# A two-stage kernel: rows gathered raw and normalised afterwards, W2 stationary in seven units

### What is the reference?

```python
def reference(x, ctx, Wq, bq, Wk, bk, Wv, bv, Wg, W1, b1, W2, b2):
    q = layernorm(x) @ Wq + bq
    k, v = ctx @ Wk + bk, ctx @ Wv + bv
    x = x + softmax(q @ k.T / sqrt(256)) @ v
    xf = layernorm(x)                            # T = 4096 rows of 256
    gates = softmax(xf @ Wg.T)                   # 8 experts
    topw, topi = top_k(gates, 2)                 # the first 1075 tokens of an expert, first choices first
    h = gelu(xf_of_slot @ W1[e] + b1[e])         # 256 -> 1024
    y = h @ W2[e] + b2[e]                        # 1024 -> 256
    return x + sum_k topw[k] * y[k]              # 0 for tokens over the capacity
```

### What was edited?

The rows stored for the gather are no longer normalised. `x1` becomes a ring of eight pairs whose rows carry, beside the 256 numbers and 8 gates, the reciprocal standard deviation and the shift; `rows` is gone, and the store reads `x1`. ScalarE normalises each gathered tile in part 3 before TensorE transposes it. The two choices are made on the unnormalised logits; only the exponentials take the logits scaled by the reciprocal deviation. Part 1 has two steps fewer, and the order behind its last step is another. The seven idle matmuls on zeros at the end of a step become four ahead of the wait for the transposed probabilities. In the third unit of the first seven experts `down_across` holds 128 columns of W2 stationary and moves 308 tokens; the result is copied by ScalarE and transposed back, six transposes, and its three bias additions and scalings come at the end of the step. GpSimd issues the three gathers of a unit ahead of its three additions.

```diff
     EW = E + 1
+    RW = ROW + 8
     XR = 8
-    STEPS = PAIRS + 6
-    RR = 6
-    X1 = 4
+    STEPS = PAIRS + 4
+    X1 = 8
...
-rows_dram = nc.dram_tensor("rows_scratch", (T + P, ROW), F32).ap()
+rows_dram = nc.dram_tensor("rows_scratch", (T + P, RW), F32).ap()
...
 ps_up, ps_turn, ps_y = bank[0:3], bank[3:5], bank[5:8]
+ps_back = (ps_y[2], ps_turn[1], ps_turn[0])
...
 ident = sb("ident", [P, P])
-zeros = sb("zeros", [P, ROW])
+zeros = sb("zeros", [P, RW])
...
-    batch, rest = divmod(s - lag - 5, 2)
+    batch, rest = divmod(s - lag - 4, 2)
...
-    chunk, rest = divmod(s - 10 - lag, CH // 2)
+    chunk, rest = divmod(s - 8 - lag, CH // 2)
     return chunk if rest == 0 and 0 <= chunk < CHUNKS - 1 else None
-def stored(p):
-    return rows_stored[p % RR // 2], 16 * (p // RR + 1)
...
     return (UT - 1) * P + tile_rows(u, UT - 1)
+def is_across(u, last):
+    return u % UE == UE - 1 and not (last and u == BODY - 1)
...
         sp.wait_ge(rows_gated, batch)
-        first = 2 * (batch - 1) % RR
-        sp.dma_start(rows_batches[batch - 1], rows[:, first:first + 2].rearrange("p n t d -> p (n t) d")).then_inc(rows_stored[first // 2], 16)
+        sp.wait_ge(shift2_made, 2 * batch)
+        first = 2 * (batch - 1) % X1
+        sp.dma_start(rows_batches[batch - 1], x1[:, first:first + 2].rearrange("p n t d -> p (n t) d")).then_inc(rows_stored[first // 2], 16)
...
             pool.wait_ge(ssq2_made, p + 1)
-            pool.wait_ge(rows1_made, p)
...
             pool.wait_ge(var2_made, p + 1)
-            pool.tensor_tensor(rstd2[:, r], var2[:, r], minus_half[:], ALU.pow).then_inc(rstd2_made, 1)
+            pool.tensor_tensor(x1[:, p % X1, :, XW], var2[:, r], minus_half[:], ALU.pow).then_inc(rstd2_made, 1)
             pool.wait_ge(rstd2_made, p + 1)
-            pool.tensor_tensor(shift2[:, r], nmean2[:, r], rstd2[:, r], ALU.mult).then_inc(shift2_made, 1)
-            pool.wait_ge(shift2_made, p + 1)
...
-            pool.wait_ge(*stored(p))
-            pool.tensor_scalar(rows[:, p % RR, 0], x1[:, p % X1, 0, 0:ROW], rstd2[:, r, 0:1], shift2[:, r, 0:1], ALU.mult, ALU.add).then_inc(rows0_made, 1)
+            pool.tensor_tensor(x1[:, p % X1, :, ROW], nmean2[:, r], x1[:, p % X1, :, XW], ALU.mult).then_inc(shift2_made, 1)
+        if batch_due(s, 0) is not None:
+            scale_logits(batch_due(s, 0))
+    def scale_logits(batch):
+        first, cut = 2 * (batch - 1) % X1, slice(4 * (batch - 1), 4 * batch)
+        pool.wait_ge(gsub_made, batch)
+        pool.wait_ge(rstd2_made, 2 * batch)
+        pool.tensor_tensor(glog[:, cut].rearrange("p (n t) e -> p n t e", t=2), gsub[:, cut].rearrange("p (n t) e -> p n t e", t=2),
+                           x1[:, first:first + 2, :, XW:XW + 1].to_broadcast([P, 2, 2, E]), ALU.mult).then_inc(glog_made, 1)
...
         step1(s)
+    scale_logits(TILES // 4)
...
             unit_tokens(it, u + 3)
+            for j in range(UT):
+                gather(it, u + 3, j)
         for j in range(UT):
-            if more:
-                gather(it, u + 3, j)
...
-        act.wait_ge(gsub_made, batch)
+        act.wait_ge(glog_made, batch)
         cut = slice(4 * (batch - 1), 4 * batch)
-        act.activation(gexp[:, cut], gsub[:, cut], ACT.Exp).then_inc(gexp_made, 1)
+        act.activation(gexp[:, cut], glog[:, cut], ACT.Exp).then_inc(gexp_made, 1)
...
             act.activation(squares2[:, p % 2], x1[:, p % X1, 1, 0:D], ACT.Square, scale=float(D) ** -0.5, bias=x1[:, p % X1, 1, ROW:XW], accum_out=mv2[:, p % 2, 1, 1:2]).then_inc(ssq2_made, 1)
-        if due(s, 5):
-            p = s - 5
-            act.wait_ge(shift2_made, p + 1)
-            act.wait_ge(*stored(p))
-            act.activation(rows[:, p % RR, 1], x1[:, p % X1, 1, 0:ROW], ACT.Identity, scale=rstd2[:, p % 2, 1:2], bias=shift2[:, p % 2, 1:2]).then_inc(rows1_made, 1)
-        if batch_due(s, 0) is not None:
-            gate_exp(batch_due(s, 0))
+        if batch_due(s, 1) is not None:
+            gate_exp(batch_due(s, 1))
...
         step1(s)
+    copy_counts(CHUNKS - 1)
     token_rows(CHUNKS - 2, 1)
-    copy_counts(CHUNKS - 1)
+    gate_exp(TILES // 4)
...
     act.activation(trash_gelu[:], b1T[:, 0:1], ACT.Gelu).then_inc(gelu_loaded, 1)
+    def normalise(it, u, j):
+        ring, m = u % 3, tile_rows(u, j)
+        act.wait_ge(rows_in[ring], 16 * UT * (2 * it + u // 3 + (ring > 0)))
+        act.sem_inc(act_waits, 1)
+        act.activation(gathered[0:m, ring, j, 0:D], gathered[0:m, ring, j, 0:D], ACT.Identity, scale=gathered[0:m, ring, j, XW:XW + 1], bias=gathered[0:m, ring, j, ROW:XW]).then_inc(rows_normed, 1)
...
+    for j in range(UT):
+        act.wait_ge(first_in[j], 16)
+        act.activation(gathered[:, 0, j, 0:D], gathered[:, 0, j, 0:D], ACT.Identity, scale=gathered[:, 0, j, XW:XW + 1], bias=gathered[:, 0, j, ROW:XW]).then_inc(rows_normed, 1)
...
         gelu(0, 0, c)
+        if c < UT:
+            normalise(0, 1, c)
+    def copy_across(it, u, half):
+        e, N = 2 * it + u // UE, unit_cols(u)
+        act.wait_ge(yT_made, KD * e + half + 1)
+        act.copy(yT[:, half, 0:N], ps_y[half][:, 0:N]).then_inc(yT_copied, 1)
...
             for j in range(UT):
+                if u + 2 < BODY:
+                    normalise(it, u + 2, j)
...
             return
+        if is_across(u, last):
+            for c in range(HC):
+                gelu(it, u + 1, c)
+                if 0 < c <= UT:
+                    normalise(it, u + 2, c - 1)
+                if c == 4:
+                    copy_across(it, u, 0)
+                if c == 5:
+                    input_high(it, u + 2)
+                if c == 6:
+                    copy_across(it, u, 1)
+            for j in range(UT):
+                scale(it, u, j)
+            return
...
                 gelu(it, u + 1, c)
+            if 0 < c <= UT and (not last or u + 2 < BODY):
+                normalise(it, u + 2, c - 1)
...
         then(dve.tensor_tensor(hot[:, c0:c1, 0], starts, wide(first), ALU.is_equal), meanwhile)
-        then(dve.scalar_tensor_tensor(out=by_row(rest, c0, c1), in0=hot[:, c0:c1, 0].rearrange("p c t e -> p c (t e)"), scalar=-2.0, in1=by_row(gexp, c0, c1), op0=ALU.mult, op1=ALU.add))
+        then(dve.scalar_tensor_tensor(out=by_row(rest, c0, c1), in0=hot[:, c0:c1, 0].rearrange("p c t e -> p c (t e)"), scalar=-3.0e38, in1=by_row(gsub, c0, c1), op0=ALU.mult, op1=ALU.add))
...
-        first = 2 * (batch - 1) % RR
+        first = 2 * (batch - 1) % X1
         dve.wait_ge(ginv_made, batch)
+        dve.wait_ge(glog_made, batch)
         inv = ginv[:, batch % 2].rearrange("p (t o) -> p t o", o=1).to_broadcast([P, 4, E])
-        dve.tensor_tensor(rows[:, first:first + 2, :, D:ROW].rearrange("p n t e -> p (n t) e"), gexp[:, 4 * (batch - 1):4 * batch], inv, ALU.mult).then_inc(rows_gated, 1)
+        dve.tensor_tensor(x1[:, first:first + 2, :, D:ROW].rearrange("p n t e -> p (n t) e"), gexp[:, 4 * (batch - 1):4 * batch], inv, ALU.mult).then_inc(rows_gated, 1)
     def gate_logits(batch):
-        first = 2 * (batch - 1) % RR
-        return rows[:, first:first + 2, :, D:ROW].rearrange("p n t e -> p (n t) e")
+        first = 2 * (batch - 1) % X1
+        return x1[:, first:first + 2, :, D:ROW].rearrange("p n t e -> p (n t) e")
+    def statistics(p):
+        dve.wait_ge(x1_made, p + 1)
+        dve.bn_stats(stat2[:, p % 2, 0], x1[:, p % X1, 0, 0:D]).then_inc(stats2_made, 1)
+    def aggregate(p):
+        dve.wait_ge(stats2_made, p + 1)
+        if p > 1:
+            dve.wait_ge(var2_made, p - 1)
+        dve.bn_aggr(mv2[:, p % 2, 0], stat2[:, p % 2, 0]).then_inc(mv2_made, 1)
...
             dve.wait_ge(x1_stored[p % X1], 16 * (p // X1 + 1))
-            if p >= X1:
-                dve.wait_ge(rows0_made, p - X1 + 2)
-                dve.wait_ge(rows1_made, p - X1 + 2)
+            dve.wait_ge(rows_stored[p % X1 // 2], 16 * (p // X1 + 1))
             for t in range(2):
-                ins = dve.scalar_tensor_tensor(out=x1[:, p % X1, t], in0=ps_att[t][:, 0:XW], scalar=pinv[:, r, t:t + 1],
+                ins = dve.scalar_tensor_tensor(out=x1[:, p % X1, t, 0:XW], in0=ps_att[t][:, 0:XW], scalar=pinv[:, r, t:t + 1],
...
             ins.then_inc(scores_read, 1)
-        if due(s, 4):
-            p = s - 4
-            dve.wait_ge(x1_made, p + 1)
-            dve.bn_stats(stat2[:, p % 2, 0], x1[:, p % X1, 0, 0:D]).then_inc(stats2_made, 1)
+        if due(s, 4) and s < STEPS - 1:
+            statistics(s - 4)
...
             dve.tensor_reduce(nmax[:, p % 2], score[:, p % 2], AX.X, ALU.max, negate=True).then_inc(score_scaled, 1)
-        batch, gated = batch_due(s, 0), batch_due(s, 1)
+        batch, gated = batch_due(s, 0), batch_due(s, 2)
...
-            dve.wait_ge(rows0_made, 2 * batch + 1)
-            dve.wait_ge(rows1_made, 2 * batch + 1)
+            dve.wait_ge(x1_made, 2 * batch)
...
             gate_sum(gated)
-        if due(s, 4):
-            p = s - 4
-            dve.wait_ge(stats2_made, p + 1)
```

(130 more changed lines are left out.)

### What did one profiled run look like?

One profiled execution on the slowest core, in us unless ns is written; L12 is line 12 of the kernel. 1 busy time (PEld: TensorE's weight loads), 2 busy tenths in 40 slices (PEclk: granted clock), 3 DMA queues, 4 the chain that ended last, 5 costly groups with the idle time before them and its releaser, 6 DMA issues. The chain is left out here.

```text
span 541.7 us, 11283 instructions
## 1 busy us (share of the span) xinstructions
PE 507.6 (94%) x3575; PEld 480.0 (89%) x3577; DVE 315.8 (58%) x880; ACT 256.4 (47%) x629; POOL 267.8 (49%) x308
## 2 busy tenths in 40 slices
PE   6999875999999999999999999999999999999990
PEld 5877643599999999999999999999999999999990
DVE  6578867846655565556655555664666456653440
ACT  3789976234453454344444434453444435433230
POOL 8367644071454545446454564455455446553332
PEclk9999985599999999999999999999999999999997
DMA  7746333153534345324522542246243423222221
GB/s 214 242 146 210 104 132 120 40 147 116 122 71 101 59 118 120 52 45 120 134 43 34 136 118 44 44 126 136 38 86 82 125 40 50 51 41 27 31 27 18
DMA packets 41788, 50.27 MB, mean 93 GB/s; under 512 B 6167, under 2 KB 37495, under 8 KB 41743
## 3 DMA queue, kind: packets, MB, share of 16 engines
q0 software_dynamic: 14944, 18.05, 20.1%
q1 hardware_dynamic: 25439, 31.18, 18.0%
q10 hardware_dynamic: 1360, 0.53, 0.4%
HBM read 32.14 MB, written 17.59 MB: 92 GB/s over the span
## 5 line engine op out<-in xcount | busy, mean ns | idle before, releaser
L538 POOL DMA_INDIRECT out_dram<-y_out,unit_token x72 | 124.8, 1734 | 187.3 <-ACT y_out L695 91.7
L682 ACT ACTIVATE h_f<-bank,b1T 128x384 f32<-128x384 f32 (+1 forms) x192 | 105.7, 555 | 128.4 <-PE bank L1314 121.7
L1050 DVE CAST h_hi<-h_f 128x384 fp32r<-128x384 f32 (+1 forms) x192 | 69.7, 363 | 163.0 <-ACT h_f L682 160.4
L1331 PE MATMUL bank<-w_hi,h_hi 128*128 128x256 f32 (+1 forms) x576 | 164.4, 285 | 0.1
L1333 PE MATMUL bank<-w_hi,h_lo 128*128 128x256 f32 (+1 forms) x576 | 162.3, 282 | 0.0
L1332 PE MATMUL bank<-w_lo,h_hi 128*128 128x256 f32 (+1 forms) x576 | 162.2, 282 | 0.0
L1310 PE MATMUL bank<-in_hi,w_hi 128*128 128x384 f32 (+1 forms) x384 | 125.5, 327 | 0.1
L1314 PE MATMUL bank<-in_lo,w_hi 128*128 128x384 f32 (+1 forms) x384 | 125.3, 326 | 0.0
L1311 PE MATMUL bank<-in_hi,w_lo 128*128 128x384 f32 (+1 forms) x384 | 125.2, 326 | 0.0
L1332 PEld LDWEIGHTS bank<-w_lo,h_hi 128*128 128x128 f32 (+1 forms) x576 | 104.7, 182 | 0.7
L1331 PEld LDWEIGHTS bank<-w_hi,h_hi 128*128 128x128 f32 (+1 forms) x576 | 104.5, 181 | 0.8 <-DVE h_lo L1055 0.3
(11 more groups left out here) (164 smaller groups left out, 548.9 us busy)
## 6 DMA issues: line engine op xcount, KB each, us to landing
w_raw<-in_L_ffn_W_dram SPq DMA_DIRECT2D x16, 1024.0 KB, 6.3
rows_scratch<-rows SPq DMA_DIRECT2D x8, 528.0 KB
out_dram<-x SPq DMA_DIRECT2D x16, 256.0 KB
x_sb<-in_x_dram SPq DMA_DIRECT2D x15, 256.0 KB, 3.3
out_dram<-y_out,unit_token POOLq DMA_INDIRECT x72, 4.1
b_wide<-in_L_ffn_b_dram SPq DMA_DIRECT2D x8, 128.0 KB, 3.2
gathered<-rows_scratch,unit_token POOLq DMA_INDIRECT x63, 2.9
wq_sb<-in_L_xattn_Wq_dram ACTq DMA_DIRECT2D x1, 256.0 KB, 4.0
```

What stands on the lines that cost most here:

```text
L538: pool.indirect_dma_start(out[:, :], bass.IndirectOffsetOnAxis(ap=unit_token[0:n_rows, u, j:j + 1], axis=0), y_out[0:n_rows, j, :], None, ...
L682: act.activation(h_f32[:, chunk % 3, 0:N], ps_up[chunk % 3][:, 0:N], ACT.Gelu, bias=cols(b1T, HC * e + c, 1)).then_inc(gelu_made, 1)
L1050: dve.tensor_copy(h_hi[u % 2][:, c, 0:N], h_f32[:, chunk % 3, 0:N]).then_inc(h_hi_made, 1)
L1331: pe.matmul(to, hi, w2_hi[par][:, c, :], start=(c == 0), stop=False)
```

### What were the times without the change?

| what | value |
|---|---|
| median of 3 runs | 543.73 us (543.59 to 543.74) |
| the profiled execution's own time / its span | 543.47 us / 541.7 us |
| busy share of the span | PE 94%, DVE 58%, ACT 47%, POOL 49% |
| 40 to 60 us (part 1): busy of 20 us | PE 17.15, DVE 15.89, ACT 18.85, POOL 15.04 |
| 60 to 80 us (part 1): busy of 20 us | PE 15.97, DVE 15.42, ACT 15.49, POOL 11.59; granted clock 0.93 |
| 80 to 104 us (end of part 1): busy of 24 us | PE 16.52, DVE 19.89, ACT 13.63, POOL 5.74; granted clock 0.50 |
| 140 to 480 us (part 3): busy of 340 us | PE 340.0, DVE 196.8, ACT 152.0, POOL 175.2; granted clock 1.00 |
| issue to landing, median | addition to the output 4.1 us, gather 2.9 us |
| gather on GpSimd | 1.0 us of the engine |
| six transposes of a unit in part 3 | 0.82 us |
| last four additions to the output start at | 520.01, 525.37, 530.00, 534.67 us |

### What was expected?

It took ScalarE's steps and VectorE's serial tail to bound part 1, and TensorE part 3, with GpSimd's additions almost as long. Terms -4 - 5 + 1 - 0.5, or 8 to 9 us of 543.7, gave 535.5 us, range 528 to 542.

### Did it help?

Change in run time: +2.5%.

The changed kernel takes 557.06 us (median of 4 runs, 556.53 to 559.1) against 543.74 us of the kernel before on the same chip, a ratio of 1.0248 with a 95% interval of 1.0219 to 1.0276: 13.3 us slower, where 8 us faster were forecast. The profiled execution took 557.04 us, its span is 555.0 us.

The account below looks back on a forecast made before the run.

Parts of the forecast that it names:

- the steps: Part 1: normalisation leaves ScalarE, 0.60 us a step, and GpSimd loses one too; about 4 us gained over the steps.
- the serial tail: End of part 1, VectorE: choosing on raw logits shortens the chain ahead of the last choice by about 5 us.
- the first normalisation: Start of part 3: the first gathered tile must be normalised before its transpose, giving 1 us back.
- Its last term: Part 3 as a whole: taken as worth nothing or 1 us, entered in the sum as -0.5 us.
- The gain of the across matmuls: Part 3, TensorE: down matmuls fall from 8.6 to 6.8 us; 0.8 us a unit net, 5 to 6 us for seven.
- the allowance: Part 3, across units: perhaps 0.4 us of waiting a unit, set against the gain of the down matmuls.
- GpSimd's round: Part 3: three gathers in a row make a unit 16.5 to 17 us, as much as TensorE then needs.
- The step that failed: End of part 3: last across unit adds at its end; twelve additions instead of ten remain, 4.7 to 5 us each.
- The other side: Part 3: gathers ahead make units 17.6 us, last additions 8 us late; costs 12 to 15 us, about 548; slower 0.09.

### Why was the prediction wrong?

The forecast was 535.5 us, 8 us faster; measured were 557.06 against 543.74 us, 13.3 us slower. The main cause is the lateness that the across units bring into the chain of additions to the output. An across unit is the third unit of one of the first seven experts, where W2 is stationary and the outputs are transposed back at the end of the step; the chain is GpSimd's 72 additions, each of which waits for the landing of the one before. With W2 moving in all third units, and all else of the change kept, the kernel took 539.85 us, 17.2 us less. With the across step kept and only its 21 additions left out it took 543.14 us, 13.9 us less; the same additions left out of the kernel without across brought 0.5 us. So about 13.5 of the 17.2 us are the late chain, and 3.7 are the across step itself.

- **Part 1: right, and the size nearly so.** The forecast took 4 us from the steps, 5 from the serial tail and gave back 1 for the first normalisation: 8 us. (Its last term, 0.5 us, is part 3's "nothing or 1 us".) Measured: the last sum 2.4 us earlier, the tail to the slot numbers 6.8 us shorter (14.1 instead of 21.0), 1.3 us back because the first gather starts 2.2 us behind the slot numbers instead of 0.9, and about 1 us for the normalisation. At the transposes of unit 2 the changed kernel is 6.7 us ahead. The steps were over-sized and the tail under-sized: ScalarE lost 0.60 us of work a step, but VectorE took over (busy 18.24 of 20 us between 40 and 60 us, before 15.89), and 2.4 us over 16 pairs, 0.15 us a pair, was gained.

- **The gain of the across matmuls: the matmuls came as priced, the waits around them did not.** The forecast was 0.8 us a unit after 0.4 us of waiting. The 48 matmuls of 308 columns run 0.14 us apart, against 72 at 0.12, and the transposes back take 0.64 us. But the next down matmul waits 0.82 us for a bias addition at the end of VectorE's step, twice the allowance, and at the across unit of the last loop body it waited 1.9 us. With the 21 additions of these units left out, the kernel with across units takes 312.9 us from the transposes of unit 2 to those of unit 20, and so does the one without: the six across steps between gained nothing. The seventh across step cost 1.1 us (unit 20 to unit 23: 57.3 against 56.2 us). By the medians the across step costs 3.7 us there; the profiled execution was the fastest (540.03 us), so where the rest of these 3.7 us lies is not shown.

- **GpSimd's round: sized a little high, and taken for the wrong thing.** The forecast feared that three gathers in a row make GpSimd's round as long as TensorE's, 16.5 to 17 us. Behind a plain unit and late, the round is 15.9 us, and with the gathers at the head and no across unit the kernel is faster than before, 539.85 us. Putting the gathers back between the additions made it worse by far: 581.75 us without across, 641.01 us with it. The gathered rows are now wanted by ScalarE early in the step, where a wait also stops the gelus; before the change TensorE wanted them first, in the middle of the step.

- **The step that failed: the late hand-over was seen at the last across unit only, and set off against a gain.** The forecast said that the last across unit hands over all three outputs at its end, so that twelve additions stand behind it instead of ten, and took part 3 as worth nothing or 1 us. Measured, part 3 lost 20.0 us: from 6.7 us ahead to 13.3 behind. Each of the seven across units hands over late. A late round of the chain takes 15.9 to 17.8 us beside a step of 17.1 us and makes up about 1 us a step, and a hand-over that is about 10 us late is not made up in the two plain units between. What waits is not the end of the kernel alone. ScalarE's scaling writes the buffer that the late addition still reads (waits of 2.17 and 4.95 us), ScalarE's normalisation waits for gathers that stand behind late additions (2.85 to 3.82 us, four times; none with the 21 additions left out), and behind both, in the same program, stand the normalisations and gelus that TensorE needs. This cost 10.8 us up to unit 22. Between units 22 and 23 another 8.7 us went, of them 3.5 for such a wait and about 1.7 for the half clock behind it; a wait of 1.9 us belongs to the across step itself and stands also in the kernel with its additions left out, where no low clock followed it. With the last across unit alone made plain the kernel still took 555.63 us, because the lag of unit 17 was still there: the additions were 10.5 us behind TensorE at that unit, and 7.6 us behind it three units later, as read against the kernel without any across unit.

- **What decides which expert loses, read from the trace and not tested.** Four of the six experts up to unit 20 lost 2.1 to 3.3 us each, and two lost nothing. In the four, and only there, the late first addition fell beside the load of 1 MB of weights and took 6.8 to 7.2 us to land; in the kernel without across units the same additions took 3.8 to 4.3 us. No run moved the load, so how much of the loss is this meeting and how much the lateness alone stays open.

- **The other side had the lateness and not its source, and too small a price**: 548 us, with gathers ahead of the additions that make GpSimd's unit 17.6 us and the last additions 8 us late. The last addition did start 13.1 us later than before (547.78 against 534.67 us), but with the same order of gathers and no across unit the kernel took 539.85 us, so the order is not what makes them late. Against TensorE the first across unit's additions were 9.5 us late (171.32 against 161.15 us without across, TensorE 0.7 us later), and those of the last about 11 us (493.76 against 477.80 us in the kernel before, TensorE about 5 us later).

The Trainium skill, DMA: Bandwidth & Descriptors, Anatomy of one DMA, gives a transfer issued by GpSimd a fixed cost of about 2.0 us, most of it the wait for the write's receipt. No trace here shows the receipt by itself, and the whole is larger: these additions, 128 rows of 1 KB each, take 3.9 us from issue to landing, median, and follow each other no closer than 4.5 us in the changed kernel. Here the chain is priced by that interval.

### What carries over to other kernels?

Before outputs are handed over later or in one burst, ask how much slack the serial chain behind them has per step: a lag is paid off at the difference of the two rounds, here about 1 us of 17, and one that returns every third step never is. A wait in an in-order engine costs what stands behind it in the program, so look at which instructions follow the scaling or the normalisation that may wait. Moving work from the producer's side of a gather to the consumer's side moves the moment at which the gather is needed, and the order of the issues has to move with it. Ask also which large transfer a late one will meet.

### What did the runs show of the hardware?

The matmuls of these kernels lie 0.120 us apart with 256 moving columns, 0.142 with 308 and 0.175 with 384 at a granted clock of 1.00, 0.46 to 0.47 ns a column, with W1 or W2 stationary (308, 384) or the hidden values (256). Behind a wait of 3.5 us TensorE's granted clock fell to half and 384 columns took 0.32 us. In the kernel with the additions left out a wait of 1.9 us near the end was followed by matmuls 0.12 us apart, at the full clock; in the changed kernel the same wait was followed by some 3 us of matmuls 0.21 us apart. An addition of 128 rows to DRAM that was issued about 1 us ahead of a 1 MB weight load took 6.8 to 7.2 us to land, against a median of 3.9 us.
